# A 16-bit copy of each stage's output for the attention's transposes, attention outputs turned by TensorE, and a new order of VectorE's work in the front stage

### What does this kernel compute?

```python
x = x + layernorm(rwkv(layernorm(x)))
y = layernorm(x)
for l in range(2):
    h = shift_token(y)               # second half of the features: one token earlier
    q, k, v = split(h @ wqkv[l], 3)  # 3 x 512, 8 heads of 64
    q, k = rotary(l2norm(q) * qs[l], l2norm(k) * ks[l])
    o = local_attention(q, k, v)     # causal, window 512
    y = y + o @ wo[l]
    h = layernorm(shift_token(y)) * lg[l] + lb[l]
    a, g = split(h @ w1[l] + b1[l], 2)   # 2 x 2730
    y = y + (a * gelu(g)) @ w2[l] + b2[l]
out = x + layernorm(y)
```

### What was edited?

Beside the float32 rows, the front (through GpSimd's queue, from `zb`) and the feed-forward of layer 0 (from `YS`) store a bfloat16 copy, `y16`. The transposes into `HQ` read that copy straight from DRAM, in two halves; the loads into `YT` are gone. The attention output is turned by four TensorE transposes and one ScalarE copy for every tile (before, for the last tile alone), not by a DMA transpose. Its product with `wo` comes one tile after its own heads and no longer two, with other PSUM banks, and the residual loads stand later in SyncE's order. In the front, VectorE's operations of one step are interleaved with those of the step before, so that fewer of them read what the one just ahead wrote; bn_stats and bn_aggr are issued apart.

```diff
-def _fills():
-    fill = {}
+def _products():
+    fill, order, banks = {}, [], []
+
+    def add(bank, *name):
+        order.append(name)
+        banks.append(bank)
+
+    for w in range(3):
+        add((6, 7, 6)[w], "qkv"[w], 2)
     for n in range(NT):
-        if n + 3 < NT:
-            for h in range(6):
+        b = 7 - n % 2
+        for h in range(8):
+            if n + 3 < NT and h < 6:
                 fill[n, h] = ("qkv"[h // 2], n + 3, 4 * (h % 2))
-        if 2 <= n < 14:
-            fill[n, 6], fill[n, 7] = ("wo0", n - 2, 0), ("wo1", n - 2, 0)
-    fill[14, 2], fill[14, 3] = ("wo0", 12, 0), ("wo1", 12, 0)
-    fill[14, 6], fill[14, 7] = ("wo0", 13, 0), ("wo1", 13, 0)
-    fill[15, 6], fill[15, 7] = ("wo0", 14, 0), ("wo1", 14, 0)
-    return fill
-
-
-FILL = _fills()
-GSEQ = ([("q", 2), ("k", 2), ("v", 2)]
-        + [FILL[n, h][:2] for n in range(NT) for h in range(8)
-           if (n, h) in FILL and FILL[n, h][2] == 0]
-        + [("ot", NT - 1), ("wo0", NT - 1), ("wo1", NT - 1)])
+                if h % 2 == 0:
+                    add((b, 13 - b, b)[h // 2], "qkv"[h // 2], n + 3)
+            if n and h == 4:
+                add(13 - b, "ot", n - 1)
+            elif n and h >= 6:
+                fill[n, h] = (f"wo{h - 6}", n - 1, 0)
+                add((13 - b, b)[h - 6], f"wo{h - 6}", n - 1)
+    add(7, "ot", NT - 1)
+    add(7, "wo0", NT - 1)
+    add(6, "wo1", NT - 1)
+    return fill, order, banks
+
+
+FILL, GSEQ, GBANK = _products()
...
-                    if n + 1 < NT:
-                        pe.wait_ge(of_in[l][n % 2], 16 * (n // 2 + 1))
-                    else:
-                        pe.wait_ge(act_done.sem, act_done.at("of", l, n))
+                    pe.wait_ge(act_done.sem, act_done.at("of", l, n))
                 product_free_pe(pe, l, f"wo{half}", n)
             for kc in range(k0, k1):
                 i = pe.matmul(R.product(f"wo{half}", n), R.OF[:, n % 2, kc, :],
@@ -642,6 +655,8 @@
                 elif g + 1 == 8 * NT:
                     zt_pe(pe, l, 0, 0)
                 fill_pe(pe, l, g, 1)
+                if g % 8 == 4 and g > 8:
+                    ot_pe(pe, l, g // 8 - 1)
                 pv_pe(pe, l, g)
             zt_pe(pe, l, 0, 1)
             ot_pe(pe, l, NT - 1)
...
-                           ).then_inc(dve_done.sem, dve_done.tick())
-            v.wait_ge(dve_done.sem, dve_done.n)
-            v.bn_aggr(MV, BS[:]).then_inc(dve_done.sem, dve_done.tick(*name))
-
-        def ln1_v(v, t):
-            v.wait_ge(*xsem(t))
-            stats_v(v, BS1, MV1[:, t, 0:2],
-                    [xsrc(t)[:, 0:512], xsrc(t)[:, 512:1024]], "m1", t)
-
-        def ln2_v(v, g):
+                v.bn_stats(BS1[:, 6 * h:6 * h + 6], xsrc(t)[:, 512 * h:512 * h + 512]
+                           ).then_inc(dve_done.sem, dve_done.tick("b1", t))
+
+        def ag1_v(v, t):
...
+                pp_v(v, ps, 1)
+                if ps:
+                    sv_v(v, ps - 1)
+                dd_v(v, ps)
+                if ps:
+                    nm_v(v, ps - 1)
+                d12_v(v, ps)
+                if g >= 0:
+                    bn2_v(v, g)
+                if ps:
+                    nq_v(v, ps - 1)
+                if g >= 0:
+                    ag2_v(v, g)
+                if ps:
+                    wk_v(v, ps - 1)
                 if ps + 6 < NT:
-                    ln1_v(v, ps + 6)
-                last = p == 3 and ps + 1 < NPS
+                    bn1_v(v, ps + 6)
                 if last:
-                    dx_v(v, ps // 4 + 1)
-                if 0 <= g < NT and not last:
-                    z_v(v, g)
-                if ps < NPS:
-                    state_v(v, ps)
+                    dx_v(v, ps // 4 + 1, 0)
+                elif g >= 0:
+                    z_v(v, g, 0)
+                if ps + 6 < NT:
+                    ag1_v(v, ps + 6)
+                if last:
+                    dx_v(v, ps // 4 + 1, 1)
+                elif g >= 0:
+                    z_v(v, g, 1)
+                state_v(v, ps)
                 if last:
                     mix_v(v, 0, ps // 4 + 1)
-                    if 0 <= g < NT:
-                        z_v(v, g)
+                    if g >= 0:
+                        z_v(v, g, 0)
+                        z_v(v, g, 1)
                     mix_v(v, 1, ps // 4 + 1)
                     mix_v(v, 2, ps // 4 + 1)
-            wkv_v(v, NPS - 1)
-            ln2_v(v, 10)
+            av_v(v, NPS - 1)
+            bn2_v(v, 10)
+            sv_v(v, NPS - 1)
+            ag2_v(v, 10)
+            nm_v(v, NPS - 1)
+            nq_v(v, NPS - 1)
+            wk_v(v, NPS - 1)
             for g in range(10, NT):
                 if g + 1 < NT:
-                    ln2_v(v, g + 1)
-                z_v(v, g)
+                    bn2_v(v, g + 1)
+                z_v(v, g, 0)
+                if g + 1 < NT:
+                    ag2_v(v, g + 1)
+                z_v(v, g, 1)
                 x1_v(v, g)
 
         def ss_v(v, l, n):
...
@@ -1004,27 +1064,20 @@
             for g in range(8 * NT):
                 n, h = g // 8, g % 8
                 pt_v(v, l, g)
-                if h == 0:
-                    if 3 <= n < NT - 1:
-                        ya_v(v, l, n - 3, 1)
-                    elif n == NT - 1:
-                        ya_v(v, l, NT - 3, 1)
+                if h == 0 and n >= 2:
+                    ya_v(v, l, n - 2, 1)
                 elif h == 1 and n:
                     rc_v(v, l, n - 1)
                 elif h == 2 and n >= NT - 2:
                     zs_v(v, l, 0, n + 2 - NT, (0,))
-                elif h == 3 and n == NT - 2:
-                    ya_v(v, l, NT - 4, 0)
                 elif h == 4 and n >= NT - 2:
-                    if n == NT - 2:
-                        ya_v(v, l, NT - 4, 1)
                     zs_v(v, l, 0, n + 2 - NT, (1,))
                 elif h == 5 and n + 3 < NT:
                     ss_v(v, l, n + 3)
                 elif h == 6 and n >= NT - 2:
                     zn_v(v, l, 0, n + 2 - NT)
-                elif h == 7 and n >= 2:
-                    ya_v(v, l, n - 2 if n < NT - 2 else n - 1, 0)
+                elif h == 7 and n:
+                    ya_v(v, l, n - 1, 0)
                 if g + 2 < 8 * NT:
                     max_v(v, l, g + 2)
             ya_v(v, l, NT - 2, 1)
@@ -1334,6 +1387,8 @@
         def of_s(s, l, n):
             R = A[l]
             s.wait_ge(pe_done.sem, pe_done.at("ot", l, n))
+            if n >= 2:
+                s.wait_ge(pe_done.sem, pe_done.at("wo", l, n - 2, 1))
             s.activation(R.OF[:, n % 2, :, :],
                          R.product("ot", n).bitcast(BF16)[:, 0:512]
                          .rearrange("p (c n) -> p c n", c=4), AF.Copy
@@ -1361,6 +1416,8 @@
                     oc_s(s, l, g - 1)
                 if g + 1 < 8 * NT:
                     ex_s(s, l, g + 1)
+                if n and h == 5:
+                    of_s(s, l, n - 1)
                 if n + 3 < NT:
                     if h in (2, 4):
...
@@ -1469,7 +1526,7 @@
             g.tensor_copy(CPP[:, cs].unsqueeze(2), PP[:, :, FT:FT + 1]
                           ).then_inc(pool_done.sem, pool_done.tick("po", ps))
             if ps:
-                g.wait_ge(dve_done.sem, dve_done.at("nm", ps - 1))
+                g.wait_ge(dve_done.sem, dve_done.at("av", ps - 1))
...
                 q = ps - 6
                 carry_g(g, ps)
+                if q >= 1:
+                    y16_g(g, q - 1)
                 if ps == NPS - 1:
                     g.wait_ge(pe_done.sem, pe_done.at("v", NPS - 1, 1))
...
                 carry2_g(g, ps)
             g.wait_ge(dve_done.sem, dve_done.at("nm", NPS - 1))
-            for n in range(3):
-                yt_g(g, 0, n)
+            y16_g(g, 9)
             qz_g(g, 0)
             for q in range(10, NT + 1):
                 if q == NT - 2:
@@ -1549,7 +1611,14 @@
                     nz_g(g, q)
                 if q > 10:
                     n3_g(g, q - 1)
-            yt_g(g, 0, 3)
+                if q > 11:
+                    y16_g(g, q - 2)
+            y16_g(g, NT - 1)
+
+        def y16_g(g, q):
+            g.wait_ge(act_done.sem, act_done.at("y0", q))
+            g.dma_start(out=y16_h[0][1 + q * 128:1 + q * 128 + 128, :], in_=zb(q)
+                        ).then_inc(y16_out[0][q % 6], 16)
 
         def qz_g(g, l):
...
-        def yt_g(g, l, n):
-            R = A[l]
-            r0 = n * 128
-            if l == 0:
-                y0_landed(g, n)
-                if n:
-                    y0_landed(g, n - 1)
-                else:
-                    g.wait_ge(zero_out, 32)
-            else:
-                g.wait_ge(yf_out[0][n % 3], 16 * (n // 3 + 1))
-                if n:
-                    g.wait_ge(yf_out[0][(n - 1) % 3], 16 * ((n - 1) // 3 + 1))
-            if n >= 4:
-                hq_landed(g, l, n - 4)
```

(134 more changed lines are left out.)

53 lines of the change are left out of this document (34 added, 19 removed).

### Where does the old version spend its time?

How to read it: one execution, slowest core, us unless ns; L and a number is a source line. 1 busy time by engine, 2 the same in 40 slices (tenths; PEclk the granted TensorE clock), 3 DMA queues, 4 the chain that set the end, 5 groups by cost and what they waited for, 6 DMA issues and landing times.

```text
span 2019.8 us, 31837 instructions; the slowest of 8 cores (2002.0 to 2019.8 us)
## 1 busy us (share of the span) xinstructions
PE 1682.1 (83%) x9784; PEld 818.2 (41%) x9784; DVE 1056.6 (52%) x1608; ACT 849.7 (42%) x1561; POOL 613.2 (30%) x718
## 2 busy tenths in 40 slices
PE   2757677647787868999999997778877999999997
PEld 1323232213454544444444443344543444444443
DVE  6989888843666773322222211667776242433423
ACT  5687878735555541222222212545552222221320
POOL 2211110228877602010101016966731011020302
PEclk9878788878999989999999998989997999999999
DMA  9501211396788858620302065689885922120201
GB/s 186 99 21 37 74 53 53 89 205 139 115 144 165 163 159 163 114 94 1 125 0 95 21 125 102 119 149 173 164 148 116 197 76 72 48 99 32 95 10 63
DMA packets 183099, 207.27 MB, mean 103 GB/s; under 512 B 107410, under 2 KB 128402, under 8 KB 182932
## 3 DMA queue, kind: packets, MB, share of 16 engines
q1 hardware_dynamic: 144852, 145.88, 26.9%
q0 software_dynamic: 38080, 59.35, 20.2%
HBM read 193.48 MB, written 46.15 MB: 119 GB/s over the span
## 4 chain that ended last, share of the span: by engine, by line
PE 55%; DVE 12%; DMA 10%; issue 8%; ACT 7%; POOL 5%; SPq 1%; DVEq 0%; ACTq 0%; POOLq 0%
PE bg_l L694 15%; PE by_l L723 15%; PE ba_l L694 14%; DMA yb<-YR_l 5%; PE psa_l L539 3%; PE psa_l L612 2%; DVE AA L890 2%; DMA OF_l<-OTK_l 2%; PE psa_l L564 2%; DVE PP L821 2%; PE psa_l L577 1%; DMA YT_l<-ya 1%; DVE MX_l L968 1%; POOL T_l L1625 1%; POOL T_l L1622 1%
## 5 line engine op out<-in xcount | busy, mean ns | idle before, releaser
L1093 DVE SCALAR_TENSOR_TENSOR HACT_l<-ba_l,SMW,GE_l 128x512 bf16<-128x512 f32 x168 | 126.1, 750 | 419.7 <-PE ba_l L694 401.5
L694 PE MATMUL bg_l<-HB_l,W1G_l 128*128 128x512 bf16 x1408 | 333.0, 379 | 0.0
L694 PE MATMUL ba_l<-HB_l,W1G_l 128*128 128x512 bf16 x1344 | 317.5, 379 | 0.0
L1414 ACT ACTIVATE GE_l<-bg_l,SMW 128x512 bf16<-128x512 f32 (+1 forms) x176 | 120.9, 687 | 449.5 <-PE bg_l L694 419.2
L723 PE MATMUL by_l<-W2P_l,HACT_l 128*128 128x512 bf16 x1408 | 307.3, 379 | 0.0
L1714 POOL TENSOR_TENSOR YS_l<-YS_l,B2B_l 128x1024 f32<-128x1024 f32 x32 | 75.2, 2349 | 623.9 <-DMA YS_l<-yb 623.9
L968 DVE TENSOR_REDUCE MX_l<-psa_l 128x1 f32<-128x640 f32 (+4 forms) x256 | 188.5, 737 | 128.3 <-PE psa_l L568 107.4
L539 PE MATMUL psa_l<-WQKV_l,HQ_l 128*128 128x512 bf16 x768 | 230.1, 399 | 10.7 <-DMA HQ_l<-YT_l 5.9
L1330 ACT ACTIVATE PRB_l<-psa_l,MX_l 128x640 bf16<-128x640 f32 (+4 forms) x256 | 186.8, 730 | 94.3 <-DVE MX_l L968 81.5
L694 PEld LDWEIGHTS bg_l<-HB_l,W1G_l 128*128 128x128 bf16 x1408 | 138.0, 98 | 167.1 <-issue 2.4
L723 PEld LDWEIGHTS by_l<-W2P_l,HACT_l 128*128 128x128 bf16 x1408 | 137.3, 98 | 163.3
(11 more groups left out here) (152 smaller groups left out, 2351.8 us busy)
## 6 DMA issues: line engine op xcount, KB each, us to landing
W1G_l<-w1i POOLq DMA_DIRECT2D x10, 2048.0 KB, 21.3
YR_l<-ya SPq DMA_DIRECT2D x32, 512.0 KB, 4.1
yb<-YR_l SPq DMA_DIRECT2D x32, 512.0 KB, 5.5
YL_l<-yb SPq DMA_DIRECT2D x64, 256.0 KB, 4.4
YS_l<-yb SPq DMA_DIRECT2D x32, 512.0 KB, 3.7
W2P_l<-w2p POOLq DMA_DIRECT2D x10, 1024.0 KB, 47.6
YT_l<-ya POOLq DMA_DIRECT2D x64, 128.0 KB, 5.2
ya<-YS_l SPq DMA_DIRECT2D x16, 512.0 KB, 2.9
```

The costliest lines, as they stand in the source:

```text
L694: i = pe.matmul(bank[:], R.W1G[j // 4][:, kc, s_ % 8 * 128: s_ % 8 * 128 + 128], R.HB[:, kc, :], start=(kc == 0), stop=(kc == CH - 1))
L1093: v.scalar_tensor_tensor(R.HACT[pr, j, :], (R.BG if last else R.BA)[jp][pr, :], smw(f"b1i{l}")[pr, 2 * j:2 * j + 1], R.GE[pr, jp, :], ALU. ...
L1414: s.activation(R.GE[po, jp, :], R.BG[jp][pi, :], AF.Gelu, bias=smw(f"b1i{l}")[pi, bc:bc + 1]).then_inc(act_done.sem, act_done.tick("gelu", ...
```

### What were the times without the change?

| | before |
|---|---|
| median of 3 runs | 2022.05 us (2021.01 to 2022.69) |
| profiled execution, its own time | 2021.34 us |
| its span on the slowest core | 2019.8 us |
| TensorE busy | 1682.1 us, 83% |
| VectorE, ScalarE, GpSimd busy | 1056.6, 849.7, 613.2 us |
| mean granted TensorE clock | 0.926 |
| 487 to 770 us (attention, layer 0): TensorE, VectorE, GpSimd busy | 220.87, 197.23, 175.93 of 283 us |
| 1262 to 1552 us (attention, layer 1): TensorE busy | 222.80 of 290 us |
| 795 to 1218 us (feed-forward, layer 0): TensorE busy | 423.00 of 423 us |
| TensorE's 1120 transposes of probabilities (128x128) | 110.1 us |
| DMA issue to landing, median: HQ, QZ, KR, OF | 4.3, 5.7, 5.5, 4.2 us |

### What was expected?

It took nearly full TensorE and GpSimd plus W1G stalls to bound attention, VectorE the front, TensorE feed-forward. Gains of 40 + 4 + 10 + 3 = 57 us gave 1966 us, range 1940 to 2000.

### What happened to the run time?

The edit saved 2.3% of the run time.

The kernel after takes 1974.67 us (median of 4 runs, 1972.76 to 1978.13), the kernel before 2021.53 us beside it: a ratio of 0.977, 95% interval 0.9753 to 0.9787, or 46.9 us less. The profiled execution of after took 1972.76 us and has a span of 1971.2 us, 48.6 us less than before.

| stretch | before, us | after, us | difference |
|---|---|---|---|
| front, to the first q, k, v product | 453.2 | 434.2 | -19.0 |
| to the first OTK of layer 0 | 58.6 | 52.0 | -6.6 |
| first to last OTK, layer 0 | 254.5 | 248.9 | -5.6 |
| to the first OTK of layer 1 (feed-forward in it) | 521.3 | 517.5 | -3.8 |
| first to last OTK, layer 1 | 260.5 | 247.0 | -13.5 |

A forecast was written before the change was run, and what follows sets the result against it.

The forecast's parts named there:

- GpSimd's relief and the clock: Attention: GpSimd loses the YT loads and the clock falls less often after stalls, 4 us more gained.
- The stall's cause: Attention: the output's DMA transpose stands behind SyncE's 17.27 us store wait; taking it off gains about 27 us a stage.
- The tile time: Attention: a tile takes about 13 us while engines run, with TensorE busy 12.46, GpSimd 12.51, VectorE 10.95.
- The price of the transposes on TensorE: Attention: four transposes a tile cost 0.4 us on a nearly full TensorE, some 7 us a stage.
- The front's order: Front, on VectorE: hand-overs cost 0.2 us, some six places a step, 16 steps; interleaving gives about 10 us.
- The end of the front: Front's end: SyncE's 27.62 us YT wait goes, but tile 9's 16-bit copy waits behind WQKV load; only 3 us.
- Feed-forward: Feed-forward: keeps TensorE full and hides its new stores, so no gain or loss was counted.
- The way to a slower kernel: Attention: transposes from DRAM load DMA engines 4 us more for each of 32 tiles; about 2060 us, slower 0.07.

### Why the time was right and part of the reasons were not

The main cause of the 46.9 us is the 16-bit copy, which takes the loads into YT out of GpSimd's queue: alone it made the kernel 41 us faster (1980.3 us beside 2021.3). VectorE's interleaved order in the front gave 16 to 19 us more (alone, 2004.09 beside 2020.31 us, ratio 0.9907). Turning the attention output on TensorE gave nothing alone (ratio 1.0017) and cost about 11 us in the changed kernel: with it undone the kernel took 1962.87 us, with it 1974.67. The prediction had put 40 of its 57 us on the turn and at most 7 on what the copy does (4 for GpSimd's relief and the clock, 3 at the front's end), and the turn gave none of it: that the time came within its range is partly luck.

The longest time between two OTK behind each of the first three W1G loads of a layer, in us, shows what each part does to the stalls:

| kernel | layer 0 | layer 1 |
|---|---|---|
| before | 26.3, 23.5, 21.2 | 27.0, 26.2, 21.4 |
| turn alone | 25.3, 26.7, 16.6 | 26.4, 24.4, 16.8 |
| copy alone | 23.1, 16.6, 23.0 | 20.6, 16.8, 15.9 |
| after (both) | 17.8, 17.4, 16.8 | 17.5, 17.4, 16.9 |
| after, transposes half a head later | 16.4, 16.6, 15.2 | 16.3, 16.5, 15.2 |

1. *The stall's cause.* The prediction said that the attention output's DMA transpose stands behind SyncE's wait of 17.27 us for a store to land, and that taking it off the queue ends the stalls. This step failed. With the wait moved behind the transpose, the kernel was only 8 us faster (2012.5 us) and the transpose itself landed 18 to 20 us late; with the transpose taken off the queue alone, the kernel was no faster. The Trainium skill, page "DMA: Bandwidth & Descriptors", section "Issuing engines are not separate DMA queues", says that DMAs of the scalar, sync and GpSimd engines run on the same 16 DMA engines whoever issued them, and here the trace agrees: a load on GpSimd's queue made transposes on SyncE's land late. The trigger is the load of W1G: with those loads moved behind attention, first to last OTK took 226.3 us and not 254.5. What the prediction did not see is a second way by which the lateness reaches TensorE. GpSimd may load YT, the input of the transposes into HQ, only when an earlier YT has been transposed; it waits for that in order, ahead of OTK, 27.6 us from 500 to 700 us of the kernel before, 13.7 us at once. So the turn alone left the first two stalls of a layer, with TensorE waiting 22.1 us for OTK from 500 to 700 us, and removed only the third, where no YT load is left to issue. The copy removes GpSimd's waits, but not every late transpose of the attention output: TensorE still waited 11.7 us for it with the copy alone. Only the two together ended the stalls, so taking that transpose off the queue is one of two conditions and not by itself the cure. The copy also saves GpSimd the issuing of the YT loads, 1.1 us a tile, which counts where that engine never pauses: 6.6 us ahead of the first OTK of layer 0. How the other 26 us, between the first and the last OTK of the two layers, divide into GpSimd's waits, its issuing and the changed traffic is not told apart.

2. *The tile time.* The prediction took a tile as 13 us long, which was the length of a window of the profile, not of a tile; from one OTK to the next, the tiles between the stalls of layer 0 took 11.4 to 16.5 us, 14.3 on average. It also took GpSimd as nearly full, busy 12.51 of those 13 us; that engine's regular work is 11 us a tile in both kernels, and 13.3 in each fourth tile. The errors partly cancelled: the two attention stages, with the stretches ahead of them, gave 29.5 us (6.6 + 5.6 + 3.8 + 13.5) where 44 were forecast, and the front gave 19.0 where 13 were.

3. *The price of the transposes on TensorE.* This term was put at 0.4 us a tile from their busy time, and busy they are 0.38 us. It was mis-sized by leaving out what they wait for: 0.95 us in each tile for ScalarE to copy k out of the PSUM bank that they write. A tile of after takes 16.5 us. With the same transposes half a head later it takes 15.1 us, and the kernel took 1944.70 us, 30 us less and 18 us less than with the turn undone. So the turn itself, well placed and beside the copy, is worth some 18 us; whether it would be worth anything without the copy at that place was not run.

4. *The front's order.* The direction was right, the size (10 us) too small: 16 to 19 us. The forecast's own factors, 0.2 us a hand-over at six places in each of 16 steps, make 19 us; it put down about half of that and gave no reason. The factors fit: a step shortened by 1.30 us (20.62 to 19.32), and a hand-over costs 0.22 us, as an operation that does not read the one ahead began 0.58 us behind the start of one of 0.66 us, but one that does began 0.80 us behind the start of one of 0.69 us. The Trainium skill, page "VectorE: DVE Perf Modes", section "The DRAIN you can't avoid", says that a next operation that is not held starts earlier than one that is. The page speaks there of operations with no wait between them, while the later start here is that of an operation that waits for a result; the trace agrees in so far as the one that does not wait for the other begins ahead of the other's end (0.58 us against 0.66).

5. *The end of the front.* The forecast of 3 us, with the copy of tile 9 behind the WQKV load as the new wait, came as said: VectorE waited 14.20 us for that copy, and of the 19.0 us that the front gained, 15.9 had been gained by the start of its last step, 3.1 behind it.

6. *Feed-forward.* Forecast as unchanged, and it was: from the first gate product of layer 0 to the q, k, v products of layer 1 445.1 us before and 444.9 after, though the new stores fall there.

7. *The way to a slower kernel.* Transposes from DRAM were feared to load the DMA engines longer, by 4 us for each of 32 tiles, with some 2060 us as the outcome; 32 times 4 us are 128, so that figure does not follow from its terms. A transpose into HQ landed after 4.3 us (median) from SBUF and after 4.1 us for each half from DRAM, and the hardware queue, which carries the transposes, took 27.0% of the DMA engines' time beside 26.9%, so this did not come about. The longest landing did grow, from 10.7 to 20.1 us.

The sum of the forecast's terms, 57 us, gives 1965 us from the 2022.05 it started with; 1966 was written.

### What carries over to other kernels?

When a stall shows one late transfer, look at every engine whose work stands in order behind the same traffic before crediting one of them: here the trace named the transpose of the attention output, and the larger gain lay in another engine that waited, in order, for another transpose (13.7 us at once) ahead of the work that TensorE needed. Two such ways can lead to one stall, and then removing one of them alone can give nothing. Price an operation that is moved to the busiest engine by what it has to wait for at its place, a PSUM bank above all, not by its busy time: half a head was worth 30 us. And measure a period between two like events, never by the window that was cut; before comparing an engine's busy time in two tiles, see that both hold the same work.

### What did the runs show of the hardware that was not expected?

- Beside a W1G load (2 MB, 20.4 to 34.6 us to landing) DMA transposes of 128 x 512 landed after up to 20.9 us, where others took 2.4; with these loads moved behind attention no transpose of the attention output took over 5.8 us.
- Issuing was slow too, where 1.2 us is usual: SyncE was held 8.41 us by a transpose from DRAM beside a W1G load, 13.04 us by one beside the WQKV load at the front's end, and, with the turn alone, 9.27 us by a transpose from SBUF.
- Two VectorE operations overlap when the second does not wait for the first: it began 0.58 us behind the start of one that took 0.66 us, while one that reads the result of the other began 0.80 us behind the start of one of 0.69 us. Over the front, 16 to 19 us of 453 came from order alone.
